# Attention heads on one core: another order of pieces, row maxima and value products within a head, with eleven probability buffers

### Which function is being tuned?

```python
q = concat([nq @ w_dq_nope, rope(nq @ w_dq_rope)])          # 32 + 64 a head
k1 = concat([ckv @ w_dk_nope, rope(x @ w_krope) / N_HEAD])  # latent keys
ks = sel @ w_selk                                           # 64 selected rows, with rope
kw = x @ w_wink                                             # window keys, with rope
a1 = softmax(q k1^T * scale, causal) v1
a2 = softmax(q ks^T * scale) vs
a3 = softmax(q kw^T * scale, causal) vw
out = (g0 * a1 + g1 * a2 + g2 * a3) @ w_proj
```

### What does the change do?

The tables are filled anew. The six pieces of q and keys move to units 0, 1, 3, 4, 5 and 6 (before 0, 1, 3, 6, 7 and 9), and the uses of `ps_q` stand in the units 0 to 10 without a gap. The 26 maxima are spread over the units 2 to 12 by one to three a unit (before: units 5 to 12 and unit 0 of the head itself, with up to five in one unit). The products with the values are taken for two units at a time, after units 4, 6, 8, 10 and 12 and units 1 and 2 of the next head (the selected keys alone), in place of one unit each time. There are eleven probability buffers in place of nine, and two buffers for the copied pair rows in place of one. No instruction of work is added or taken away. Left out of the diff are the edits that only follow from the tables (indices of uses, the second copy buffer).

```diff
@@ -713,7 +713,7 @@
     HALF0 = 4
     SEL = UNITS - 1
     BANKS = 3
-    SLOT_OF = (6, 0, 5, 2, 8, 4, 7, 3, 1, 0, 5, 6, 2, 4, 8, 7, 3, 1, 6, 0, 2, 5, 4, 7, 3, 1)
+    SLOT_OF = (2, 4, 0, 1, 7, 9, 5, 6, 8, 10, 2, 1, 3, 4, 5, 6, 0, 7, 2, 1, 8, 9, 10, 5, 3, 6)
     SLOTS = max(SLOT_OF) + 1
     MROW = slice(QK, QK + 3)
     QKM = QK + 3
...
@@ -739,18 +739,20 @@
         same = [x for x in range(CH) if places[x] == places[c]]
         return (0, max(x for x in same if x < c)) if c > same[0] else (-1, same[-1])
 
-    PV_LAG = 3
+    PV_AT = {4: [(0, 0), (0, 1)], 6: [(0, 2), (0, 3)], 8: [(0, 4), (0, 5)], 10: [(0, 6), (0, 7)],
+             12: [(0, 8), (0, 9)], 1: [(1, 10), (1, 11)], 2: [(1, 12)]}
     OWN_AT = 8
 
 
-    USES = {0: ("q", 0), 1: ("win", 0), 2: ("max", 1), 3: ("lat", 0), 4: ("pair", 1), 5: ("sel", 0), 6: ("q", 1),
-            7: ("win", 1), 8: ("pair", 0), 9: ("lat", 1), 11: ("max", 0)}
+    USES = {0: ("q", 0), 1: ("win", 0), 2: ("max", 1), 3: ("lat", 0), 4: ("q", 1), 5: ("win", 1), 6: ("lat", 1),
+            7: ("pair", 1), 8: ("sel", 0), 9: ("pair", 0), 10: ("max", 0)}
+    AT = {use: u for u, use in USES.items()}
     AHEAD = {("max", 1): 0, ("pair", 1): -1, ("sel", 0): -1, ("pair", 0): 0}
     PIECES = [use for use in USES.values() if use[0] in ("q", "win", "lat")]
     BY_ACT = [use for use in USES.values() if use[0] in ("q", "win", "lat", "max")]
     BY_DVE = [use for use in USES.values() if use[0] != "lat"]
     NP, NU, NA, ND = len(PIECES), len(USES), len(BY_ACT), len(BY_DVE)
-    COPY_A = {2: (-1, 1), HALF0 + PV_LAG: (0, 0)}
+    COPY_A = {2: (-1, 1), 7: (0, 0)}
     COPY_B = 3
 
 
...
@@ -758,8 +760,8 @@
     MAX0 = len(MAXES)
     MAXES += [(4, 2, 0)] + [(qi, kind, part) for kind in range(2) for qi in range(4, TQ) for part in range(2)]
     NM = len(MAXES)
-    MAX_AT = {5: (0, 3, 1), 6: (3, 5, 1), 7: (5, 7, 1), 8: (7, 9, 1), 10: (9, 13, 1), 11: (13, 17, 1), 12: (17, 21, 1),
-              0: (21, 26, 0)}
+    MAX_AT = {2: (0, 1), 3: (1, 3), 4: (3, 5), 5: (5, 7), 6: (7, 10), 7: (10, 13), 8: (13, 16), 9: (16, 19),
+              10: (19, 22), 11: (22, 24), 12: (24, 26)}
     NEEDS = {0: 1, 1: 2, 5: 3, MAX0: 4, MAX0 + 1: 5, MAX0 + 9: 6}
 
     with ExitStack() as ctx:
...
@@ -784,7 +786,7 @@
         prob = [sb(f"prob{j}", [P, BANK]) for j in range(SLOTS)]
         w_winv, w_dv = prob[0:KD], prob[KD][0:KL, :]
         top = [sb(f"row_max{j}", [P, TQ, 3, 2]) for j in range(2)]
-        sA, sB = sb("pair_rows", [P, BANK]), sb("sel_rows", [P, BANK])
+        sA, sB = [sb(f"pair_rows{j}", [P, BANK]) for j in range(2)], sb("sel_rows", [P, BANK])
         mixes = sb("mixes", [P, 2, 4, 2])
         share = sb("share", [P, 4, 2])
         part = sb("o_part", [P, 4, 2, VH])
...
@@ -917,14 +919,14 @@
                         ahead, half = COPY_A[u]
                         head = head_of(i, hd, ahead)
                         wait_alone(act, pv_done, head * UNITS + (HALF0, SEL)[half], passed)
-                        if not (isinstance(i, int) and head == 0 and half == 0):
-                            wait_alone(act, use_mm, (period - 1 + (1 - half)) * NU + use_index((4, 8)[half]) + 1, passed)
-                        act.copy(sA[:], ps_a[:]).then_inc(a_copied, 1)
+                        if not (isinstance(i, int) and head == 0):
+                            wait_alone(act, use_mm, (period - 1) * NU + use_index(AT["pair", half]) + 1, passed)
+                        act.copy(sA[half][:], ps_a[:]).then_inc(a_copied, 1)
                     if u == COPY_B and there(i, hd, -1):
                         head = head_of(i, hd, -1)
                         wait_alone(act, pv_done, (head + 1) * UNITS, passed)
                         if not (isinstance(i, int) and head == 0):
-                            wait_alone(act, use_mm, (period - 1) * NU + use_index(5) + 1, passed)
+                            wait_alone(act, use_mm, (period - 1) * NU + use_index(AT["sel", 0]) + 1, passed)
                         act.copy(sB[:], ps_b[:]).then_inc(b_copied, 1)
                     if there(i, hd):
                         head = head_of(i, hd, 0)
...
@@ -1157,9 +1158,8 @@
                             pe.matmul(out[:, 0:P], big, future_k, start=False, stop=False)
                     mm.then_inc(score_mm, 1)
 
-                def row_maxima(i, hd, u, j):
-                    ahead = MAX_AT[u][2]
-                    head, par = head_of(i, hd, ahead), (hd + ahead) % 2
+                def row_maxima(i, hd, j):
+                    head, par = head_of(i, hd, 1), (hd + 1) % 2
                     qi, kind, part = MAXES[j]
                     if j in NEEDS:
                         wait_alone(pe, made, head * NP + NEEDS[j], passed)
...
@@ -1205,21 +1205,19 @@
                     mm.then_inc(pv_done, 1)
 
                 def unit(i, hd, u):
-                    maxes = list(range(*MAX_AT[u][0:2])) if u in MAX_AT and there(i, hd, MAX_AT[u][2]) else []
+                    maxes = list(range(*MAX_AT[u])) if u in MAX_AT and there(i, hd, 1) else []
                     for which in range(2):
                         if there(i, hd):
                             scores(i, hd, u, which)
                         if which < len(maxes):
-                            row_maxima(i, hd, u, maxes[which])
+                            row_maxima(i, hd, maxes[which])
                     if u in USES:
                         use_bank(i, hd, u)
-                    if len(maxes) > 2:
-                        row_maxima(i, hd, u, maxes[2])
-                    ahead, w = (0, u - PV_LAG) if u >= PV_LAG else (-1, u - PV_LAG + UNITS)
-                    if there(i, hd, ahead):
-                        times_values(i, hd, ahead, w)
-                    for j in maxes[3:]:
-                        row_maxima(i, hd, u, j)
+                    for later, w in PV_AT.get(u, ()):
+                        if there(i, hd, -later):
+                            times_values(i, hd, -later, w)
+                    for j in maxes[2:]:
+                        row_maxima(i, hd, j)
 
                 over_heads(pe, unit)
 
```

More of the change, by code:

```diff
@@ L826, in over_heads @@
                     unit(NH // 2 - 1, hd, u)
-            for u in range(6):
+            for u in range(AT["sel", 0] + 1):
                 unit(NH // 2 - 1, 2, u)
@@ L858, in _ @@
                         sp.dma_start(kT[par][kind][0][MROW, :], k.max_rows[kind, :, 0:T]).then_inc(ind_in, 16)
-                last_piece = use_index(9) + 1
+                last_piece = use_index(AT["lat", 1]) + 1
                 with sp.Fori(0, NH // 2 - 1) as i:
@@ L1006, in unit @@
                 def unit(i, hd, u):
-                    maxes = list(range(*MAX_AT[u][0:2])) if u in MAX_AT and there(i, hd, MAX_AT[u][2]) else []
+                    maxes = list(range(*MAX_AT[u])) if u in MAX_AT and there(i, hd, 1) else []
                     for j in maxes[:2]:
-                        reduce_max(i, hd, u, j)
+                        reduce_max(i, hd, j)
                     evacuate(i, hd, u)
                     for j in maxes[2:]:
-                        reduce_max(i, hd, u, j)
+                        reduce_max(i, hd, j)
                 def evacuate(i, hd, u):
@@ L1044, in evacuate, with reduce_max @@
                                                    ).then_inc(dve_read, 1)
-                def reduce_max(i, hd, u, j):
-                    ahead = MAX_AT[u][2]
-                    head, par = head_of(i, hd, ahead), (hd + ahead) % 2
+                def reduce_max(i, hd, j):
+                    head, par = head_of(i, hd, 1), (hd + 1) % 2
                     qi, kind, span = MAXES[j]
@@ L1122, in use_bank @@
                     else:
-                        src = sA if kind == "pair" else sB
+                        src = sA[half] if kind == "pair" else sB
                         if kind == "pair":
@@ L1136, in scores @@
                     if u == 0 and which == 0:
-                        wait_alone(pe, act_read, head * NA + act_uses_before(11) + 1, passed)
-                        wait_alone(pe, dve_read, head * ND + dve_uses_before(11) + 1, passed)
+                        wait_alone(pe, act_read, head * NA + act_uses_before(AT["max", 0]) + 1, passed)
+                        wait_alone(pe, dve_read, head * ND + dve_uses_before(AT["max", 0]) + 1, passed)
                     if u == HALF0 and which == 0:
-                        wait_alone(pe, act_read, (head + 1) * NA + act_uses_before(2) + 1, passed)
-                        wait_alone(pe, dve_read, (head + 1) * ND + dve_uses_before(2) + 1, passed)
+                        wait_alone(pe, act_read, (head + 1) * NA + act_uses_before(AT["max", 1]) + 1, passed)
+                        wait_alone(pe, dve_read, (head + 1) * ND + dve_uses_before(AT["max", 1]) + 1, passed)
                     back, c0 = before_on(c, BANK_OF)
```

### Where does the old version spend its time?

How to read it: one execution, slowest core, us unless ns; L and a number is a source line. 1 busy time by engine, 2 the same in 40 slices (tenths; PEclk the granted TensorE clock), 3 DMA queues, 4 the chain that set the end, 5 groups by cost and what they waited for, 6 DMA issues and landing times. The chain is left out here.

```text
span 4901.8 us, 189947 instructions
## 1 busy us (share of the span) xinstructions
PE 4311.6 (88%) x75384; PEld 2987.7 (61%) x75384; DVE 3130.3 (64%) x17296; ACT 1903.9 (39%) x6735; POOL 638.4 (13%) x715
## 2 busy tenths in 40 slices
PE   8965889898879898876999999999999999997668
PEld 5622333333323333335889889888989888987346
DVE  5645555555245555544888788878878878886341
ACT  4411333333323334342444444444444444443121
POOL 0000333333033333323000000000000000000002
PEclk9986899999989999995555555555555555555769
DMA  2100000000000000010000000000000000000024
GB/s 70 35 28 7 4 4 4 3 4 2 21 3 5 2 3 2 2 46 2 4 4 4 5 4 4 4 5 4 4 5 4 4 5 4 4 4 3 14 93 114
DMA packets 52909, 66.91 MB, mean 14 GB/s; under 512 B 22185, under 2 KB 44721, under 8 KB 52110
## 3 DMA queue, kind: packets, MB, share of 16 engines
q1 hardware_dynamic: 47706, 51.51, 3.3%
q0 software_dynamic: 3072, 4.26, 0.5%
q10 hardware_dynamic: 1332, 0.02, 0.0%
HBM read 49.42 MB, written 6.36 MB: 11 GB/s over the span
## 5 line engine op out<-in xcount | busy, mean ns | idle before, releaser
L938 ACT ACTIVATE prob<-ps_s 128x512 f32<-128x512 f32 (+4 forms) x832 | 408.0, 499 | 635.7 <-PE ps_s L1154 617.8
L1616 PEld LDWEIGHTS ps_lstm<-hp,wh 128*128 128x128 f16 x12276 | 414.7, 106 | 265.1 <-DVE hp L1855 237.7
L1616 PE MATMUL ps_lstm<-hp,wh 128*128 128x2 f16 x12276 | 491.5, 167 | 92.2 <-DVE hp L1855 29.8
L1616 PE MATMUL ps_sru<-hp,wr 128*128 128x2 f16 x12276 | 469.6, 165 | 32.6 <-DVE hp L1876 32.6
L1710 ACT ACTIVATE gates<-pre 128x12 f32<-128x12 f32 x1024 | 219.2, 214 | 717.7 <-DVE pre L1754 717.7
L1622 PE MATMUL ps_sru<-hp,wr 128*128 128x4 f16 x12276 | 470.0, 166 | 3.9 <-DVE hp L1827 3.9
L1622 PE MATMUL ps_lstm<-hp,wh 128*128 128x4 f16 x12276 | 469.9, 166 | 0.0
L1616 PEld LDWEIGHTS ps_sru<-hp,wr 128*128 128x128 f16 x12276 | 406.5, 104 | 36.4 <-DVE hp L1876 36.4
L1622 PEld LDWEIGHTS ps_sru<-hp,wr 128*128 128x128 f16 x12276 | 406.5, 104 | 4.4 <-DVE hp L1827 4.4
L1622 PEld LDWEIGHTS ps_lstm<-hp,wh 128*128 128x128 f16 x12276 | 406.5, 104 | 0.0
L895 POOL TENSOR_TENSOR raw<-raw,rot 64x512 f32<-64x512 f32 x128 | 161.4, 1261 | 1466.2 <-DVE rot L1036 1455.5
(11 more groups left out here) (450 smaller groups left out, 10469.0 us busy)
## 6 DMA issues: line engine op xcount, KB each, us to landing
ex_w<-in_fc_dram SPq DMA_DIRECT2D x16, 1024.0 KB
moe_w<-in_ew_dram SPq DMA_DIRECT2D x8, 1024.0 KB, 6.0
wk<-in_w_wink_dram SPq DMA_DIRECT2D x32, 96.0 KB, 2.0
rows_scratch<-rows SPq DMA_DIRECT2D x1, 2112.0 KB, 7.8
xT<-in_xT_dram SPq DMA_DIRECT2D x2, 1024.0 KB, 9.1
moe_w<-in_sw_dram SPq DMA_DIRECT2D x2, 1024.0 KB, 9.4
x_res<-in_xT_dram SPq DMA_DIRECT2D x2, 1024.0 KB, 6.4
out_dram<-base_rows SPq DMA_DIRECT2D x1, 2048.0 KB, 7.5
```

What stands on the lines that cost most here:

```text
L938: act.activation(prob[SLOT_OF[c]][0:rows, 0:n], ps_s[BANK_OF[c]][0:rows, 0:n], ACT.Exp, scale=SCALE / QK_SCALE ** 2).then_inc(exp_done, 1)
L1616: pe.matmul(ps[:, s, 1, place[c], :], w2[:, q, c * P:(c + 1) * P], hp[:, q, 0, :], start=False, stop=False, skip_group_check=True)
```

### What were the times without the change?

| | |
|---|---|
| median of 3 runs | 4914.04 us |
| lowest, highest | 4897.02, 4916.25 us |
| profiled execution, its time | 4903.55 us |
| profiled execution, its span | 4901.8 us |
| granted TensorE clock, mean of the span | 0.718 |
| TensorE matmuls busy | 4311.6 us, 88% |
| VectorE busy | 3130.3 us, 64% |
| ScalarE busy | 1903.9 us, 39% |
| GpSimd busy | 638.4 us, 13% |

### What was predicted before the run?

TensorE was taken to set the pace through the heads, with only its idle time and slower clock to win. Savings of 2.1 us a head (67 us) plus 13 us of clock made 80 us: 4834 us, range 4765 to 4905.

### Did it help?

The changed kernel takes 5033.16 us (median of four runs, 5025.32 to 5045.12) against 4913.12 us. By the medians it is 120 us slower, where 79 us faster than 4913 was forecast.

A forecast was written before the change was run, and what follows sets the result against it.

The forecast's parts named there:

- The waits and gaps were to shrink by 2.1 us a head: TensorE in the heads: shorter waits and gaps, less an added wait for GpSimd, save 2.1 us a head, 67 us in all.
- What bounds the heads: Heads: TensorE sets the pace, busy 178 of 200 us; only its idle time and slower clock can be won.
- The spread would take 1.9 of 2.6 us a head from the wait for the reductions: TensorE's wait for VectorE to empty the maxima's banks: at most three maxima a unit take away 1.9 of 2.6 us a head.
- The first maxima might come before GpSimd has made their pieces, for 0.6 us a head: First maxima of a head: they may come before GpSimd has made their pieces, adding 0.6 us a head.
- The forecast's rival: Maxima at units 2, 3, 5 wait about 1 us each; head 1 us longer, 4950 us; chance of slower 0.10.
- The pieces' bank would wait 0.3 us a head less: TensorE's wait for the bank of the pieces, 1.7 us a head: mostly stays, moved, with 0.3 us less.
- The clock of the first batch would come back by half, for 13 us: First batch, clock 0.96 to 0.97: less idling returns up to 1.7 us a head in 16 heads; half counted, 13 us.
- the small gaps around the value products halve with the pairs: TensorE's small gaps between value products and the rest: pairs halve their number, an estimated 0.5 us a head.

### Why was the prediction wrong?

It forecast 4834 us, 79 below the time before. The kernel took 5033 us, 2.53% more (2.22 to 2.84%). **The main cause: the new order leaves TensorE idle longer in every head, and TensorE then runs a part of most heads at half clock.** Two steps failed. The waits and gaps were to shrink by 2.1 us a head, and TensorE's idle time grew, in the second batch by 2.6 us a head. The clock was counted as a gain of 13 us, and it cost about 86. With 29 useless products a head (0.22 us each) put into those waits, and nothing else changed, the clock of the second batch went from 0.91 to 1.00 and the ratio to the kernel before from 1.0253 to 1.0078. That is 1.75 points, 86 us. The second batch gives the cleanest split, as the kernel before and the filled one both run it at 1.00: the mean head (distance of the once-a-head copies of the selected values) was 48.1 us before, 53.2 us after and 49.2 us with the waits filled, so 4.0 of the 5.1 us are the clock and at most 1.1 us the longer order: the order on every engine is fixed, and added products can only lengthen it. In the first batch the filled head took 48.8 us, against 49.2 us before and 52.3 us after. The waits come from two edits, the value products in pairs and the maxima placed early, and each is slow without the other.

- *What bounds the heads* was right: TensorE's order, with idle time and clock as the only terms that could move. Matmuls, reductions and exponentials stayed as many; VectorE and ScalarE were as busy as before, and only TensorE was busy longer, by 48 us.
- *The spread would take 1.9 of 2.6 us a head from the wait for the reductions* was wrong. It stayed at 2.5 us in the first batch (9.3 us in 200). The step looked at how many maxima stand in a unit and not at what TensorE has beside them. The pairs empty every second unit of value products, so the reductions of VectorE show. With the products back at one unit each, this wait in the second batch was 2.8 us in 200 in place of 9.9, about 0.7 us a head, as forecast; but TensorE then waited 12.7 us for GpSimd, in which VectorE can catch up. With the maxima later as well, and no wait on GpSimd, it was 8.4 us. With the pairs as the only edit it grew to 17.2 us, from 9.9 in the kernel before, and the kernel was 1.15% slower (0.79 to 1.51%).
- *The first maxima might come before GpSimd has made their pieces, for 0.6 us a head*: right mechanism, a fifth of the size. It was 2.9 us a head (10.8 us in 200), at three places. VectorE's three writes take 0.68 us each, and GpSimd's three steps on a query or window piece 1.26, 0.61 and 1.15 us, 5.1 us in all; with the gaps between them, the query piece whose product ended at 1720.79 us was finished at 1726.56 us, 5.8 us later. In the change, three users stand one and a half units behind their product. Without pairs, the pieces and maxima of the change gave 1.78% (1.37 to 2.18%); with every maximum that had waited for GpSimd at least a unit later it was 0.13% (-0.03 to 0.30%). The forecast's rival had these waits nearly right (maxima at units 2, 3 and 5, about 1 us each; they came at units 2, 3 and 7, with 0.74, 0.88 and 1.11 us in one head). Its 4950 us was still 83 us short, as it left the clock where it was.
- *The pieces' bank would wait 0.3 us a head less* was wrong in sign: 1.7 us became 2.2 us. Yet moving the pieces alone changed the time by 0.17% (-0.02 to 0.35%), so this by itself is not what made the kernel slow; beside the pairs it may add half a per cent (1.15% with pairs alone, 1.68% with pairs and pieces, and the intervals just overlap).
- *The clock of the first batch would come back by half, for 13 us* failed hardest. It rested on one long wait of 1.96 us with a slow stretch behind it. The second batch of the kernel before has the same wait, 1.91 us, at a clock of 1.00, so the length of one wait did not decide. In the changed kernel no wait from 1650 to 2060 us is over 1.7 us, but waits of 1.26, 0.74 and 0.88 us lie within 9.3 us, among products of which most have 128 or 256 columns, and the clock falls. What exactly decides stays open: the kernel before has waits of 1.91 and 1.27 us within 7.7 us in its second batch, as much idle time in as short a stretch, and keeps 1.00 there. What the runs show is the sum over a head (11.0% idle before and 14.8% after, from 1700 to 1900 us) and that filling the waits brings 1.00 back. The clock moved between the two levels within a head: 0.50 from 1734 to 1740 us, 1.00 from 1746 us. The Trainium skill, "TensorE: Matmul & The Clock Gate", in the section "A second HAM failure mode: psum-queue depth-cycling", tells of another kernel, with products of 512 columns, in which frequent micro-idles of TensorE between groups of matmuls make its clock swing between the two levels. The trace agrees with that, with waits of 0.7 to 1.7 us. As a rival in the forecast it stood only in half a sentence ("the clock falls as often as before in both batches"); that the second batch could lose a clock of 1.00 was not considered, and there it cost most: the mean head went from 48.1 to 53.2 us, against 49.2 to 52.3 in the first batch.

That the small gaps around the value products halve with the pairs was not measured apart; whatever they save is less than what the pairs cost. The costs don't add up: from the kernel with only the pieces moved, pairs cost 1.5%, the early maxima 1.6%, both 2.4%. The late maxima together with pairs weren't run, nor the early maxima without the early pieces that they need.

### What carries over to other kernels?

Work between a producer's instruction and its reader is cover; before regrouping it (pairs in place of singles), write down for each wait how much of it lay there, in us beside the length of the other engines' chain (5.8 us here). Where waits bring the clock down, they cost more than their length: in the second batch TensorE's idle time grew by 2.6 us a head (11.0% of 48.1 us, then 14.8% of 53.2 us), the head by 5.1 us; with the waits filled and the clock at 1.00, the head was only 1.1 us longer than before. A mean clock of 1.00 in a stage is something to lose, and filling the idle time is a cheap experiment to tell waits from clock.

### What did the runs show of the hardware?

Products that nobody reads kept the clock up. With 29 products of 0.22 us a head ahead of the waits, both batches of the heads ran at 1.00, where the changed kernel without them ran at 0.93 and 0.91, and the kernel before at 0.96 to 0.97 and 1.00. The whole profile had a mean clock of 0.726 for 0.709 without them.
